# Second attention on eight Trainium2 cores: the mask products of two key-major tiles placed together

## The chip, the cores and the metric

The kernel runs as one program on the 8 cores of one Trainium2 chip. Each core has a TensorE (PE) for matrix products, a VectorE (DVE), a ScalarE (ACT), a GpSimd (POOL), and a SyncE (SP) that issues most transfers. Every engine works through its own list of instructions in order and waits on semaphores for the others. The metric is the device time of the slowest core in microseconds (us); lower is better.

## What is computed

The reference is two transformer layers whose normalisations are modulated by a conditioning vector (adaLN). Layer 0 has a small attention (8 heads) and a routed low-rank FFN, layer 1 has a causal attention with 32 query heads over 8 key/value heads of 16 dimensions, and a second FFN with expert weights. The change touches the second attention alone:

```python
q = (x @ wq).reshape(b, s, 32, 16)
k = jnp.repeat((x @ wk).reshape(b, s, 8, 16), 4, axis=2)
v = jnp.repeat((x @ wv).reshape(b, s, 8, 16), 4, axis=2)
scores = jnp.einsum('bihd,bjhd->bhij', q, k) * SCALE
scores = jnp.where(causal, scores, jnp.finfo(scores.dtype).min)
attn = jax.nn.softmax(scores, axis=-1)
out = jnp.einsum('bhij,bjhd->bihd', attn, v)
return out.reshape(b, s, 512) @ wo
```

The batch has 4 samples of 512 tokens. Two cores share a sample: each owns 256 of its queries and sees all 512 keys.

## The kernel before

The second attention works on scores twice. The **query-major** products (jobs `x1.0` to `x1.47`, banks X0 and X1 in turn, line 1530) have queries on the partitions. VectorE adds the mask and takes row maxima from them (line 1073). The maxima are turned onto key-major rows by four transposes (`maxima_turned1`, job `mx1.g.pr`, bank T, line 1538), and ScalarE copies them into rows 96 to 127 of `QS` (line 647), so that the next product subtracts each query's maximum.

The **key-major** products (jobs `e1.0` to `e1.47`, called units or tiles below, banks K0, K1 and K2 in turn, line 1549) have keys on the partitions. Each K/V head has six, of 512, 384, 512, 384, 512 and 256 columns (`KM1`). Onto the first block of each product a second product adds the causal mask: identity (bf16) times `maskk`, 128 columns or twice 128 (line 1551). Only this mask product raises the semaphore that says that the bank is full. ScalarE then takes the exponential from the bank into `PR` (line 797), which frees the bank. A key-major tile waits for the bank of the tile three before it.

When the six exponentials of a head are there, `values1(kh)` sums values with 16 products of 32 columns of weights (line 1569). ScalarE copies the result to `raw`, `strips_turned1` transposes it (line 1578), VectorE divides it into `otok`, and for every second head `values_turned1` transposes that (line 1587).

What sets the order is written by hand. TensorE runs a loop over the tiles `u` = 0 to 47: tile `u` with its mask, then the query-major products that are due (up to `ahead1(u)`; the last ones come at tile 27), then at `u % 6 == 1` `values1`, at `u % 6 == 4` `strips_turned1`, at `u % 12 == 6` `values_turned1`, then what the table `BETWEEN1` lists for this `u`. ScalarE runs its own loop over the same `u`: the exponential of tile `u`, then its part of what `BETWEEN1` lists for `u`, then at `u % 6 == 2` the copy to `raw`:

```python
BETWEEN1 = [(0, "q", 2), (1, "mx", 0, 1), (1, "q", 3), (4, "sk", 1, 2), (5, "sq", 2, 0), (6, "sq", 2, 1),
            (8, "mx", 1, 0), (9, "sk", 1, 3), (10, "mx", 1, 1), (11, "sq", 3, 0), (12, "sq", 3, 1),
            (20, "mx", 2, 0), (22, "mx", 2, 1), (25, "ms", 5), (32, "mx", 3, 0), (34, "mx", 3, 1)]
```

Here `sk` and `sq` are the stacks of keys and queries for the next step (TensorE lines 1189 and 1192, then ScalarE copies to `KS`, line 652, or `QS`, line 647), and `mx` is the turning of maxima. All of `sk`, `sq`, `mx` and `ms` go through the one bank T: on TensorE each waits until ScalarE has copied the one before it out of T.

Of the kernel before, what the change touches and what calls it, by code (L numbers as in the profile page):

```python
# [22 lines left out]
P = 128  # L23
D = 512
N = 512
TT = N // P
CH = D // P
OWN = P // 2
# [25 lines left out]
KW = [NQ - OWN * kt for kt in range(TT)]  # L54
# [3 lines left out]
KM1 = [(0, 0, 1), (1, 0, 1), (0, 1, 1), (1, 1, 1), (2, 0, 2), (3, 0, 2)]  # L58
# [96 lines left out]
def ahead1(unit):  # L155
    return min(STEPS * len(QM1), 10 + 4 * (unit + 1), 12 + unit + unit // 3)
# [9 lines left out]
def build(nc, t):  # L166
    with ExitStack() as ctx:
        def sb(name, shape, dt=F32):
            return ctx.enter_context(nc.sbuf_tensor(name, shape, dt))
# [11 lines left out]
        QS = sb("QS", [P, STEPS, REP // 2, TT, 2 * OWN], F32R)  # L181
        KS = sb("KS", [P, KV, N], F32R)
# [33 lines left out]
        maskk = sb("maskk", [P, P], BF16)  # L216
        ident = sb("ident", [P, P])
        identb = sb("identb", [P, P], BF16)
# [89 lines left out]
        def bank(job):  # L308
            return ps[JOBS[job][0]]

        def free(eng, job):

            b, _, r, _ = JOBS[job]
            if r:
                eng.wait_ge(read[b], r)

        def filled(eng, job):

            b, n, _, _ = JOBS[job]
            eng.wait_ge(full[b], n + 1)  # L320

        def drained(eng, job, short=0):

            b, _, _, r = JOBS[job]
            eng.wait_ge(read[b], r - short)

        def fill(job):
            return full[JOBS[job][0]]
# [275 lines left out]
        def between(table, unit, steps):  # L604

            for at, what, *which in table:
                if at == unit:
                    steps[what](*which)
# [515 lines left out]
        def _(pe):  # L1124
# [226 lines left out]
            for i in range(2):  # L1351
                job = f"tr0.{i}"
# [8 lines left out]
                for q in (2 * i, 2 * i + 1):  # L1361
                    job = f"y0.{q}"
# [157 lines left out]
            def query_major1(n):  # L1520
                g, (pr, tq, ks) = n // nq, QM1[n % nq]
                job = f"x1.{n}"
                if n % nq == 0:
                    drained(pe, f"sk1.{g}")
                    drained(pe, f"sq1.{g}.0")
                elif n % nq == nq // 2:
                    drained(pe, f"sq1.{g}.1")
                free(pe, job)
                w = (tq + 1) * P
                pe.matmul(bank(job)[:, 0:len(ks) * w].rearrange("p (k n) -> p k n", k=len(ks)), QS[0:STACK, g, pr, tq, :],  # L1530
                          KS[0:STACK, 2 * g + ks[0]:2 * g + ks[0] + len(ks), 0:w], start=True, stop=True).then_inc(fill(job), 1)

            def maxima_turned1(g, pr):
# [4 lines left out]
                    mm = pe.transpose(bank(job)[:, tq * P:(tq + 1) * P], mpad[:, pr, tq * JW:tq * JW + P], ident[:, :])  # L1538
                mm.then_inc(fill(job), 1)

            def key_major1(n):
                g, kh = n // nk, n // len(KM1)
                kt, pr, n_pr = KM1[n % len(KM1)]
                job = f"e1.{n}"
                if n % nk in (0, 2):
                    drained(pe, f"mx1.{g}.{pr}")
                free(pe, job)
                dst = bank(job)[:, 0:n_pr * 2 * KW[kt]].rearrange("p (r t n) -> p r t n", r=n_pr, n=2 * OWN)
                pe.matmul(dst, KS[:, kh, kt * P:(kt + 1) * P], QS[:, g, pr:pr + n_pr, kt:TT, :], start=True, stop=False)  # L1549

                pe.matmul(dst[:, :, 0, :], identb[:, :], maskk[:, None, :].to_broadcast([P, n_pr, 2 * OWN]),  # L1551
                          start=False, stop=True).then_inc(fill(job), 1)

            def values1(kh, kts):

                if kh == 0 and kts[0] == 0:
                    drained(pe, "v1")
                    pe.wait_ge(s_init, 14)
                job = f"pv1.{kh}"
                if kts[0] == 0:  # L1560
                    free(pe, job)
                drained(pe, f"e1.{kh * len(KM1) + max(n for n, (block, _, _) in enumerate(KM1) if block in kts)}")
                for kt in kts:
                    at = PAD + (kt * KV + kh) * STRIP
                    for r in range(REP):
                        o = KOFF[kt] + r // 2 * 2 * KW[kt]
                        own = PR[:, kh % 2, o:o + 2 * KW[kt]].rearrange("p (t a n) -> p t a n", a=2, n=OWN)[:, :, r % 2, :]
                        dst = bank(job)[r * STRIP:(r + 1) * STRIP, kt * OWN:NQ].rearrange("p (t n) -> p t n", n=OWN)
                        mm = pe.matmul(dst, vals[:, at:at + STRIP], own, start=(kt == 0), stop=(kt == TT - 1))  # L1569
                if kts[-1] == TT - 1:  # L1570
                    mm.then_inc(fill(job), 1)

            def strips_turned1(kh):

                job = f"pk1.{kh}"
                free(pe, job)
                for u in range(UT):
                    mm = pe.transpose(bank(job)[:, NQ + u * P:NQ + (u + 1) * P], raw[:, kh % 2, u * P:(u + 1) * P], ident[:, :])
                mm.then_inc(fill(job), 1)

            def values_turned1(g):

                job = f"tr1.{g}"
                free(pe, job)
                drained(pe, f"pk1.{2 * g}")
                for u in range(UT):
                    mm = pe.transpose(bank(job)[:, u * P:(u + 1) * P], otok[:, u, g * P:(g + 1) * P], ident[:, :])  # L1587
                mm.then_inc(fill(job), 1)
# [19 lines left out]
            pe.wait_ge(s_const, 7)  # L1608
            for u in range(UNITS1):
                key_major1(u)  # L1610
                for n in range(ahead1(u - 1), ahead1(u)):
                    query_major1(n)
                if u >= 7 and u % len(KM1) == 1:
                    values1((u - 7) // len(KM1), range(TT))
                if u >= 10 and u % len(KM1) == 4:
                    strips_turned1((u - 10) // len(KM1))
                if u >= 18 and u % (2 * len(KM1)) == 6:
                    values_turned1((u - 18) // (2 * len(KM1)))
                between(BETWEEN1, u, {"ms": mod_sums, "mx": maxima_turned1, "q": queries1,
                                      "sk": key_stack, "sq": query_stack1})  # L1620
# [33 lines left out]
            for c in range(CH):  # L1654
                for k, (hi, a) in enumerate(((h3R, a_hi[1]), (h3R, a_lo[1]), (h3L, a_hi[1]))):
                    mm = pe.matmul(bank("ar1")[:, 0:NQ], a[:, c, :], hi[:, c, 0:NQ], start=(c == 0 and k == 0),  # L1656
                                   stop=(c == CH - 1 and k == 2))
# [85 lines left out]
```

## Time and profile before

| | |
|---|---|
| median of 3 runs | 214.97 us (214.71 to 216.89) |
| profiled execution | 215.59 us; its slowest core (core 5) spans 213.5 us |
| spans of the 8 cores | 209.8 to 213.5 us |
| PE busy | 191.5 us (90%), 1402 products and 1402 weight loads |
| DVE busy | 114.9 us (54%) |
| ACT busy | 91.9 us (43%) |
| POOL busy | 79.9 us (37%) |
| L797, 48 exponentials of the second attention | 24.0 us, mean 527 ns; 14.5 us idle ahead of them for L1551 |
| L1549, 48 key-major products | 18.8 us, mean 415 ns |
| L1551, 48 mask products | 11.9 us, mean 247 ns |
| L1530, 48 query-major products | 21.4 us, mean 467 ns |

The second attention's key-major loop runs from about 125 to 185 us of the span. "PE" is the matrix product, "PEld" the weight load ahead of it. Products are pipelined: one starts while the one before it is still ending, so the distance between two starts says what a product costs in a run of products, and its duration says when its result is there. An arrow in a row names the instruction whose end released the one that waited.

### The profile page before, as it was taken

The page shows a single profiled execution, that of the slowest core. Times are in us where ns is not written, and L with a number is a line of the kernel's source. Part 1 is how long each engine was busy: PE and PEld are TensorE (multiplying, and loading weights), DVE is VectorE, ACT ScalarE, POOL GpSimd, SP SyncE. Part 2 cuts the span into 40 slices and gives each one's busy share as a digit, 9 for nine tenths or more (in the row PEclk, how much of TensorE's full clock was granted, in tenths as well). Part 3 has the DMA queues.
Part 4 walks back from the last instruction along what each step waited for, and adds up shares of the span by engine and source line. Part 5 has one row for each costly group of instructions (what it writes and reads, how often), then busy time and mean ns, then how long its engine had stood idle before and what let it go on. Part 6 is the DMA issues. An engine that isn't in the chain of part 4 may idle for free. (4 is left out here: it accounts for less than half of the span.)

```text
span 213.5 us, 3785 instructions; the slowest of 8 cores (209.8 to 213.5 us)
## 1 busy us (share of the span) xinstructions
PE 191.5 (90%) x1402; PEld 132.1 (62%) x1402; DVE 114.9 (54%) x343; ACT 91.9 (43%) x177; POOL 79.9 (37%) x110
## 2 busy tenths in 40 slices
PE   3698999899989999988997899789898889899994
PEld 3655675456444688766976676566465556548781
DVE  1622388877404895898603674665866400057342
ACT  3824287557771322102125334775553677401110
POOL 7610000603999364043200003329999800313400
PEclk9969999999999999999999589999999999999999
DMA  6998996009999940901473000074000300000002
GB/s 134 276 303 302 281 340 216 12 11 249 326 285 183 243 143 23 361 8 52 98 253 144 0 0 3 1 201 143 5 0 3 80 21 3 0 0 3 0 0 98
DMA packets 13907, 25.64 MB, mean 120 GB/s; under 512 B 2029, under 2 KB 5121, under 8 KB 13890
## 3 DMA queue, kind: packets, MB, share of 16 engines
q1 hardware_dynamic: 13578, 25.39, 40.2%
q8 instruction: 11, 0.18, 0.3%
q10 hardware_dynamic: 312, 0.02, 0.1%
q14 instruction: 6, 0.05, 0.1%
HBM read 24.34 MB, written 0.54 MB: 117 GB/s over the span
## 5 line engine op out<-in xcount | busy, mean ns | idle before, releaser
L797 ACT ACTIVATE PR<-K 128x512 f32<-128x512 f32 (+2 forms) x48 | 24.0, 527 | 14.7 <-PE K L1551 14.5
L1530 PE MATMUL X<-KS,QS 96*128 96x512 f32 (+2 forms) x48 | 21.4, 467 | 4.0 <-DVE mpad L1073 2.9
L942 DVE TENSOR_REDUCE mpad<-X 128x1 f32<-128x512 f32 x32 | 20.3, 683 | 4.6 <-PE X L1229 4.5
L701 ACT ACTIVATE PR<-K 128x512 f32<-128x512 f32 x32 | 17.7, 602 | 6.3 <-PE K L1247 5.7
L1073 DVE CUSTOM_DVE_ANT_0 war<-X,maskq 128x128 f32<-128x128 f32 (+2 forms) x32 | 14.0, 455 | 10.8 <-PE X L1530 10.6
L1073 DVE CUSTOM_DVE_ANT_0 wqk<-X,maskq 128x256 f32<-128x256 f32 (+2 forms) x32 | 16.1, 522 | 6.5 <-PE X L1530 6.4
L1549 PE MATMUL K<-QS,KS 128*128 128x512 f32 (+2 forms) x48 | 18.8, 415 | 0.0
L1530 PEld LDWEIGHTS X<-KS,QS 96*128 96x128 f32 x48 | 9.8, 210 | 8.4 <-DVE mpad L1073 6.9
L1247 PE MATMUL K<-QS,KS 128*128 128x512 f32 x32 | 13.2, 442 | 0.6 <-ACT PR L701 0.6
L1161 PE MATMUL K<-ident 128*128 128x128 f32 x52 | 10.0, 358 | 3.4 <-POOL mpad L479 3.4
L515 POOL TENSOR_TENSOR wbase<-wbase,gate 128x512 f32<-128x512 f32 x8 | 10.0, 1274 | 7.8 <-DMA gate<-mod_rows 7.8
L647 ACT ACTIVATE QS<-T 32x512 fp32r<-32x512 f32 (+1 forms) x17 | 10.0, 591 | 6.3 <-PE T L1538 2.2
L1229 PE MATMUL X<-KS,QS 96*128 96x512 f32 x32 | 12.2, 410 | 0.1
L1161 PEld LDWEIGHTS K<-ident 128*128 128x128 f32 x52 | 9.0, 261 | 5.1 <-POOL mpad L479 3.4
L1551 PE MATMUL K<-maskk,identb 128*128 128x128 bf16 (+1 forms) x48 | 11.9, 247 | 0.0
L505 POOL TENSOR_SCALAR otok<-raw 128x256 f32<-128x256 f32 x1 | 1.1, 1097 | 27.1 <-ACT raw L620 27.1
L505 POOL TENSOR_SCALAR hT<-wv 128x256 f32<-128x256 f32 x1 | 1.1, 1082 | 26.6 <-PE X L1482 26.6
L491 POOL TENSOR_TENSOR rstd<-vareps,half 128x1 f32<-128x1 f32 x14 | 10.4, 742 | 1.2 <-POOL vareps L489 0.2
L1549 PEld LDWEIGHTS K<-QS,KS 128*128 128x128 f32 x48 | 9.2, 191 | 1.4 <-issue 0.7
L525 POOL TENSOR_TENSOR w_lo<-wbase,w_hi 128x512 fp32r<-128x512 f32 x8 | 10.0, 1273 | 0.0
L557 POOL TENSOR_TENSOR x<-x,gbias 128x512 f32<-128x512 f32 x4 | 5.2, 1293 | 12.4 <-DVE oT L1014 8.6
L489 POOL TENSOR_TENSOR vareps<-mv,epscol 128x1 f32<-128x1 f32 x14 | 2.7, 189 | 18.9 <-DVE mv L832 18.8
(286 smaller groups left out, 444.9 us busy)
## 6 DMA issues: line engine op xcount, KB each, us to landing
wmod<-in_wmod SPq DMA_DIRECT2D x10, 1024.0 KB, 10.9
wmod<-in_wmod SPq DMA_DIRECT2D x4, 512.0 KB, 9.2
wmod<-mod_rows SPq DMA_DIRECT2D x3, 512.0 KB, 4.1
x<-in_x SPq DMA_DIRECT2D x4, 256.0 KB, 4.9
wbase<-in_wbase SPq DMA_DIRECT2D x1, 1024.0 KB, 10.9
gate<-mod_rows SPq DMA_DIRECT2D x2, 512.0 KB, 6.1
wq<-in_wq SPq DMA_DIRECT2D x1, 1024.0 KB, 15.6
wo<-in_wo SPq DMA_DIRECT2D x4, 256.0 KB, 13.6
```

The source lines that it names most:

```text
L491: gp.tensor_tensor(rstd[:, q:q + 1], vareps[:, q:q + 1], half[:, :], ALU.pow).then_inc(s_rstd, 1)
L515: gp.tensor_tensor(w, w, gate[0:w.shape[0], which, :], ALU.mult).then_inc(s, 1)
L701: act.activation(pr_slots[:, u % PR_SLOTS, :], bank(f"e0.{u}")[:, :], ACT.Exp).then_inc(drain(f"e0.{u}"), 1)
L797: act.activation(PR[:, kh % 2, o:o + w], bank(f"e1.{u}")[:, 0:w], ACT.Exp, scale=HD1 ** -0.5)\
L942: dve.tensor_reduce(maxima_of(s % 2, 0)[:, qt, k:k + 1], bank(job)[:, :], AX.X, ALU.max).then_inc(drain(job), 1)
L1073: dve.tensor_tensor_reduce(out=junk[n % 2][:, o:o + w], in0=bank(job)[:, o:o + w], in1=maskq[:, N - w:N], scale=1.0, scalar=-BIG, op0=ALU. ...
L1161: pe.matmul(bank(job)[:, 0:P], ident[:, :], ident[:, :], start=True, stop=True)
L1229: pe.matmul(bank(job)[:, :], QS0[0:STACK, h // 2, qt * P:(qt + 1) * P], KS[0:STACK, h, :], start=True, stop=True).then_inc(fill(job), 1)
L1247: pe.matmul(bank(job)[:, :], KS[:, h, kt * P:(kt + 1) * P], QS0[:, h // 2, :], start=True, stop=True)\
L1530: pe.matmul(bank(job)[:, 0:len(ks) * w].rearrange("p (k n) -> p k n", k=len(ks)), QS[0:STACK, g, pr, tq, :], KS[0:STACK, 2 * g + ks[0]:2 * ...
L1549: pe.matmul(dst, KS[:, kh, kt * P:(kt + 1) * P], QS[:, g, pr:pr + n_pr, kt:TT, :], start=True, stop=False)
L1551: pe.matmul(dst[:, :, 0, :], identb[:, :], maskk[:, None, :].to_broadcast([P, n_pr, 2 * OWN]), start=False, stop=True).then_inc(fill(job), 1)
```

## The change

The mask product leaves `key_major1` and becomes a function `masked1`. Tiles 0 and 1 are as before. From tile 2 on, an even tile's mask is not issued behind its own product but in the next turn of the loop, behind the odd tile's product, directly ahead of the odd tile's mask. What stands between the two tiles (query-major products, strips and values turned, the items of `BETWEEN1` for the even tile) is now issued ahead of the even tile's mask. ScalarE's and VectorE's lists are the same as before, no product is added or dropped, and the semaphores are raised by the same products.

```diff
+            def keys_of(n):
+
+                kt, _, n_pr = KM1[n % len(KM1)]
+                return bank(f"e1.{n}")[:, 0:n_pr * 2 * KW[kt]].rearrange("p (r t n) -> p r t n", r=n_pr, n=2 * OWN)
+
             def key_major1(n):
                 g, kh = n // nk, n // len(KM1)
                 kt, pr, n_pr = KM1[n % len(KM1)]
@@
                 free(pe, job)
-                dst = bank(job)[:, 0:n_pr * 2 * KW[kt]].rearrange("p (r t n) -> p r t n", r=n_pr, n=2 * OWN)
-                pe.matmul(dst, KS[:, kh, kt * P:(kt + 1) * P], QS[:, g, pr:pr + n_pr, kt:TT, :], start=True, stop=False)
-
-                pe.matmul(dst[:, :, 0, :], identb[:, :], maskk[:, None, :].to_broadcast([P, n_pr, 2 * OWN]),
-                          start=False, stop=True).then_inc(fill(job), 1)
+                pe.matmul(keys_of(n), KS[:, kh, kt * P:(kt + 1) * P], QS[:, g, pr:pr + n_pr, kt:TT, :], start=True, stop=False)
+
+            def masked1(n):
+                n_pr = KM1[n % len(KM1)][2]
+                pe.matmul(keys_of(n)[:, :, 0, :], identb[:, :], maskk[:, None, :].to_broadcast([P, n_pr, 2 * OWN]),
+                          start=False, stop=True).then_inc(fill(f"e1.{n}"), 1)
@@
             for u in range(UNITS1):
                 key_major1(u)
+                if u < 2:
+                    masked1(u)
+                elif u % 2:
+                    masked1(u - 1)
+                    masked1(u)
                 for n in range(ahead1(u - 1), ahead1(u)):
                     query_major1(n)
```

TensorE's list around tiles 10 and 11, before. `K<-QS,KS` is a key-major product (512 columns is tile 10, 256 is tile 11), `K<-maskk,identb` its mask, `X<-KS,QS` a query-major product, `A<-ident,raw` the strips turned, `T<-ident,mpad` the maxima turned, `T<-hTR,pick` the first product of a query stack:

```order
L1549 MATMUL K<-QS,KS 128x512
L1551 MATMUL K<-maskk,identb 128x2x128
L1530 MATMUL X<-KS,QS 128x512
L1578 MATMUL A<-ident,raw 128x128 x2
L1538 MATMUL T<-ident,mpad 128x128 x4
L1549 MATMUL K<-QS,KS 128x256
L1551 MATMUL K<-maskk,identb 128x256
L1530 MATMUL X<-KS,QS 128x512
L1189 MATMUL T<-hTR,pick 96x256
```

and after the change:

```order
L1553 MATMUL K<-QS,KS 128x512
L1530 MATMUL X<-KS,QS 128x512
L1584 MATMUL A<-ident,raw 128x128 x2
L1538 MATMUL T<-ident,mpad 128x128 x4
L1553 MATMUL K<-QS,KS 128x256
L1557 MATMUL K<-maskk,identb 128x2x128
L1557 MATMUL K<-maskk,identb 128x256
L1530 MATMUL X<-KS,QS 128x512
L1189 MATMUL T<-hTR,pick 96x256
```

Tile 10's mask has moved behind a query-major product, two strips, four transposes and tile 11's product.

TensorE's list for the last four tiles (44 to 47), before; `X<-PR,vals` is the first of the value sums of the last head:

```order
L1549 MATMUL K<-QS,KS 128x512
L1551 MATMUL K<-maskk,identb 128x128
L1549 MATMUL K<-QS,KS 128x384
L1551 MATMUL K<-maskk,identb 128x128
L1549 MATMUL K<-QS,KS 128x512
L1551 MATMUL K<-maskk,identb 128x2x128
L1578 MATMUL A<-ident,raw 128x128 x2
L1549 MATMUL K<-QS,KS 128x256
L1551 MATMUL K<-maskk,identb 128x256
L1569 MATMUL X<-PR,vals 32x256 x4
```

and after:

```order
L1553 MATMUL K<-QS,KS 128x512
L1553 MATMUL K<-QS,KS 128x384
L1557 MATMUL K<-maskk,identb 128x128 x2
L1553 MATMUL K<-QS,KS 128x512
L1584 MATMUL A<-ident,raw 128x128 x2
L1553 MATMUL K<-QS,KS 128x256
L1557 MATMUL K<-maskk,identb 128x2x128
L1557 MATMUL K<-maskk,identb 128x256
L1575 MATMUL X<-PR,vals 32x256 x4
```

Tile 44's mask has moved behind tile 45's product, and tile 46's behind the two strips and tile 47's product. In the changed file the same products have line numbers that are higher by 4 to 6.

## Rows read from the trace of the kernel before

**Rows 1.** Chain that ended last, tiles 32 to 37: start us, us, what

```profile
172.10 0.47 ACT PR L797
...
172.72 0.59 ACT QS L647
...
174.68 0.56 ACT QS L647
...
175.30 0.39 ACT PR L797
...
175.83 1.29 PE X L1569 x32
```

**Rows 2.** Stretches: us, busy PE PEld DVE ACT POOL, PEclk, DMA share, GB/s

```profile
115.00:118.00 3.00, 1.86 (x10) 1.25 (x10) 1.09 (x3) 1.09 (x3) 0.00 (x0) 1.00 0.01 5
118.00:121.00 3.00, 2.62 (x7) 1.86 (x8) 2.07 (x8) 0.43 (x1) 0.00 (x0) 0.51 0.00 0
142.00:150.00 8.00, 7.27 (x67) 4.87 (x65) 4.96 (x25) 5.65 (x12) 6.97 (x8) 1.00 0.51 168
```

**Rows 3.** Timeline, tiles 44 to 47: start us, us, engine, line [idle before <-releaser]

```profile
181.49 0.50 PE L1549 MATMUL K<-QS,KS 128*128 128x512 f32 x1
181.83 0.10 PEld L1551 LDWEIGHTS K<-maskk,identb 128*128 128x128 bf16 x1 [0.15 <-issue]
...
181.83 0.20 PEld L1549 LDWEIGHTS K<-QS,KS 128*128 128x128 f32 x1
181.87 0.42 PE L1549 MATMUL K<-QS,KS 128*128 128x384 f32 x1
182.10 0.60 ACT L797 ACTIVATE PR<-K 128x512 f32<-128x512 f32 x1 [0.96 <-PE K L1551]
...
182.59 0.38 ACT L647 ACTIVATE raw<-A 128x256 f32<-128x256 f32 x1
...
183.03 0.44 PE L1578 MATMUL A<-ident,raw 128*128 128x128 f32 x2 [0.26 <-ACT raw L647]
...
183.43 0.28 PE L1551 MATMUL K<-maskk,identb 128*128 128x256 bf16 x1
...
184.28 1.29 PE L1569 MATMUL X<-PR,vals 128*32 128x256 f32 x32 [0.56 <-ACT PR L797]
```

**Rows 4.** Timeline, a 384-column tile behind a query-major product (tile 15)

```profile
149.52 0.34 PE L1549 MATMUL K<-QS,KS 128*128 128x384 f32 x1
149.70 0.23 PE L1551 MATMUL K<-maskk,identb 128*128 128x128 bf16 x1
```

**Rows 5.** Timeline, tile 5's mask, key copies, first product of the query stack

```profile
134.58 0.28 PE L1551 MATMUL K<-maskk,identb 128*128 128x256 bf16 x1
...
134.66 1.26 ACT L652 ACTIVATE KS<-T,consts 96x512 fp32r<-96x512 f32 x2 [0.63 <-PE T L1192]
...
135.97 0.36 PE L1189 MATMUL T<-hTR,pick 128*96 128x256 f32 x1 [0.98 <-ACT KS L652]
```

**Rows 6.** Timeline, tile 9's mask and the first product of the key stack

```profile
141.02 0.23 PE L1551 MATMUL K<-maskk,identb 128*128 128x128 bf16 x1
...
141.68 0.48 PE L1189 MATMUL T<-hTR,pick 128*96 128x512 f32 x1
```

**Rows 7.** Timeline, tile 11's mask and the first product of the query stack

```profile
144.42 0.28 PE L1551 MATMUL K<-maskk,identb 128*128 128x256 bf16 x1
...
145.14 0.36 PE L1189 MATMUL T<-hTR,pick 128*96 128x256 f32 x1 [0.20 <-ACT QS L647]
```

**Rows 8.** Timeline, the masks of tiles 33 and 35

```profile
172.52 0.23 PE L1551 MATMUL K<-maskk,identb 128*128 128x128 bf16 x1
...
174.61 0.28 PE L1551 MATMUL K<-maskk,identb 128*128 128x256 bf16 x1
```

**Rows 9.** Timeline, tile 38's product and the value sums of the head before

```profile
177.05 0.50 PE L1549 MATMUL K<-QS,KS 128*128 128x512 f32 x1
...
180.27 1.29 PE L1569 MATMUL A<-PR,vals 128*32 128x256 f32 x32
```

## The prediction

> **What bounds the kernel now.** I read the chain that ended last first, then the stretches, then the timeline around the places where the order changes. The chain says what the end waits for. Between tiles 32 and 37 it doesn't stay on TensorE: it goes from an exponential of ScalarE (172.10) to the copy of turned maxima (172.72), over raw, strips and transposes to the next copy of maxima (174.68), to tile 35's exponential (175.30), and only then to the value sums (175.83) [rows 1]. So once the query-major products have run out, what counts is how soon ScalarE gets each tile. The stretches show the earlier part: TensorE is busy 7.27 of 8 us between 142 and 150, ScalarE 5.65 and VectorE 4.96 [rows 2]. There TensorE is nearly the bound, and idles where it waits for a copy by ScalarE: 0.98 us before the query stack at tile 5 and 0.20 at tile 11 [rows 5, 7]. In the last head it waits 0.26 us for raw and 0.56 us for an exponential [rows 3].
>
> **What TensorE gains.** A 384-column product lasts 0.34 us behind a query-major product [rows 4] and 0.42 us behind a mask [rows 3]: the 0.20 us load of its weights does not fit behind so short a product, and costs 0.08 us. From a mask's start to the next product's start are 0.04 us (181.83 to 181.87) [rows 3]. A mask on its own thus costs 0.12 us. Of two masks together the second keeps this price; the first costs the step to the second alone. No row shows a mask behind a mask. The step is at least the 0.04 us above and at most about the 0.10 us of the mask's own weight load. A pair saves 0.02 to 0.08 us, and 23 pairs 0.5 to 1.8 us if all of it counted. Much of it falls just ahead of a wait, where it is lost; I count 0.25 us.
>
> The Trainium skill (TensorE: Matmul & The Clock Gate, LDWEIGHTS) puts a weight load at columns / 1.2, an estimate of 0.107 us for 128 columns. The row has 0.20 us for the product's weights and 0.10 us for the bf16 mask's, so the measurement decides for the first. By the page's figure less would be left uncovered behind a mask and the gain would be nearer to nothing; the sum below doesn't use it.
>
> **What ScalarE loses: the rule.** ScalarE's list is unchanged and in order. An even tile's exponential now waits for a mask that comes one turn later, and everything behind it in ScalarE's list waits with it: the copies of stacks and maxima out of bank T and the copy to raw. On TensorE the next user of T, the strips and the value sums wait for those. The prices are these. An exponential starts 0.27 us behind its mask's start (181.83 to 182.10) [rows 3]; for the wider masks, which last 0.28 instead of 0.23 us [rows 6, 7], I take 0.32. A 512-column exponential holds ScalarE 0.49 us (182.10 to 182.59) [rows 3] up to 0.62 us (172.10 to 172.72) [rows 1] before the next item. A copy of maxima lasts 0.59 us [rows 1], and TensorE goes on 0.06 us after a copy's end (182.97 to 183.03) [rows 3]. I put the even mask where the odd one stands now, less up to 0.12 us for the mask that is gone in front of it.
>
> **Early waits, added one to another, since bank T is used in turn.**
> - Tile 4 to 5. Tile 4's mask comes at about 134.50 instead of well before; its exponential at 134.82; the two key copies, which took 1.26 us from 134.66 [rows 5], start at 135.31 to 135.44, and the query stack, at 135.97 now, at 136.63 to 136.76. That is 0.66 to 0.79 us later; I take 0.7.
> - Tile 8 to 9. Mask 8 at 140.90 (141.02 less 0.12) [rows 6], exponential 141.17, copy of maxima 141.66 to 141.79, its end 142.25 to 142.38, key stack at 142.31 to 142.44 instead of 141.68: 0.63 to 0.76; I take 0.7.
> - Tile 10 to 11. Mask 10 at 144.42 [rows 7], exponential 144.74, copy 145.23 to 145.36, query stack at 145.88 to 146.01 instead of 145.14: 0.74 to 0.87; I take 0.8.
>
> VectorE runs in this part with less than two thirds of the time busy (4.96 of 8 us) [rows 2], so later query-major products are not caught up by it. At tiles 2, 6, 12, 14 and 16 to 31 an even tile has nothing behind it on ScalarE that TensorE needs at once; I put them at nothing, covered by the query-major products or value sums issued in between. Where that cover fails, as perhaps with the strips at tile 22, the price is a few tenths and lies inside the range.
>
> **Late waits.** Here nothing stands between the tiles that would hide it.
> - Tiles 32 to 35. Mask 32 comes at 172.40 (172.52 less 0.12) [rows 8], its exponential at 172.67 instead of 172.10: 0.57 us later. The chain carries that over maxima, raw and strips to tile 35's product, whose mask goes from 174.61 to 175.18 [rows 8]. Mask 34 stands just ahead, at 175.1; exponential 34 at 175.42; the copy of maxima at 175.91 to 176.04; exponential 35 (0.49 to 0.62 later) at 176.40 to 176.66; it lasts 0.39 and the value sums follow 0.14 later [rows 1]: 176.93 to 177.19 instead of 175.83. That is 1.1 to 1.36 us; I take 1.2.
> - Head 7 (tiles 44 to 47), from the start of tile 44's product. Tile 45's product starts at 0.34, its mask's place is 0.18 later [rows 4], so mask 44 comes at 0.52 instead of 0.34 [rows 3]; exponential 0.79, raw 1.28, end 1.66, strips 1.72 (1.54 now). Tile 47's mask is 0.40 behind the strips (183.03 to 183.43) [rows 3]: mask 46 at 2.1, exponential 46 at 2.42, exponential 47 at 2.91 to 3.04, its end 0.39 and the sums 0.14 later [rows 1]: 3.44 to 3.57. Now it is 2.79 (181.49 to 184.28) [rows 3]: 0.65 to 0.78; I take 0.7.
> - Head 6 (tiles 38 to 43) has the same shape and a floor of 3.44 to 3.57 as well; now it takes 3.22 (177.05 to 180.27) [rows 9]: 0.22 to 0.35; I take 0.25.
>
> What lies behind the last value sums (projection, normalisation, FFN) starts later by the same amount and finds nothing that would give it back. GpSimd's last split waits for tile 47's mask and moves with it.
>
> **Sum.** 0.7 + 0.7 + 0.8 + 1.2 + 0.7 + 0.25 = 4.35 us of waits, less 0.25 us: 4.1 us. On the profiled execution (215.59 us, span 213.5) that is 219.7; on the median of the runs shown (214.97, 0.6 lower) 219.1 us, which I forecast. The lower ends of all waits give 4.0 us, less all of 1.8 us: 2.2; the upper ends give 4.9 with no gain. The forecast's own range is 217.2 to 219.9.
>
> **Rivals.**
> - The clock falls once more (0.10). Between 115 and 118 TensorE was busy 1.86 of 3 us, and in the next three the granted clock was 0.51, the lower of its two levels (1.2 instead of 2.4 GHz) [rows 2]. The 7.27 us of work between 142 and 150 will spread over some 10 us, with holes of half a microsecond to one, near that share. At half the clock the 2.62 us busy in a 3 us stretch are 1.3 us too many, once or twice: 5.4 to 6.7 us in all, 220.4 to 221.7. Against it: the holes are shorter than the work between them. The Trainium skill (TensorE: Matmul & The Clock Gate, What's actually happening) says that the throttled state is the default and activity releases it; the trace agrees.
> - The early waits are absorbed (0.15): VectorE or the banks X turn out to set the pace there, and the products shifted within a turn fill the holes. Then 2.15 us of late waits less 0.25 remain: 1.9 us, 216.9 us. For it: VectorE is near TensorE's pace for some heads. Against it: the waits on bank T stop TensorE itself.
> - TensorE's gain rules (0.05). If the mask's weights, being the same, cost the second time as little as the 0.04 us step, and ScalarE's items turn out to be served in time, 23 pairs give 0.5 to 1.8 us: 213.2 to 214.5, faster. It decides once the waits add up to less than the gain, that is under 1.8 us; the last heads alone have 2.15, and ScalarE idles 0.96 us before exponential 44 already [rows 3].
> - Gain and waits cancel (0.04): about 215.
>
> The forecast itself has 0.66. A measurement of this kernel tells about 1% (2.15 us) from no change. Slower by over 1%: the forecast, the clock, and less than half of the absorbed case, 0.83. Within 1%: 0.14. Faster by over 1%: 0.03. The range, 216.9 to 221.3 us, reaches from the absorbed case to most of the clock case.
>
> **What would show it.** Right: exponentials in pairs 0.5 us apart; the first stack product at tile 5 waiting some 1.6 us for `KS`, that at tile 9 about 0.8 and at tile 11 about 1.0 for `QS`; the value sums of the last two heads 3.4 to 3.6 us behind their head's second third (tile 38 and tile 44); the idle time ahead of L797 well over 14 us; mask starts in pairs 0.04 to 0.10 us apart. Wrong: waits at these places as short as before, VectorE waits that shrink by what ScalarE's grow, or a half-clock stretch behind 140 us.

## The result, and the profile after

The changed kernel is slower: over five runs each the ratio to the kernel before is 1.033, with a 95% interval of 1.026 to 1.041. On 215.2 us that is 7.1 us (5.5 to 8.8). The profiled execution took 222.67 us with a span of 220.6 us, against 215.59 and 213.5 us. The medians are further apart (231.8 against 215.21 us) because in three of the five executions one die ran at a lower granted clock; the ratio leaves those out, and every number below is from other executions or from cores of a die that ran undisturbed. The forecast was 219.1 us and the range ended at 221.3 us: the sign was right, and the size lay outside. (215.2 us and the 214.97 us ahead of the prediction are medians of five and of three executions of the same kernel.)

The page of the kernel after, its head and the costliest groups that bear on the loop (columns as in the page of before):

```profile
span 220.6 us, 3785 instructions; the slowest of 8 cores (215.7 to 220.6 us)
PE 193.6 (88%) x1402; PEld 134.0 (61%) x1402; DVE 115.0 (52%) x343; ACT 92.0 (42%) x177; POOL 79.9 (36%) x110
...
L797 ACT ACTIVATE PR<-K 128x512 f32<-128x512 f32 (+2 forms) x48 | 24.1, 525 | 24.2 <-PE K L1557 23.8
L1530 PE MATMUL X<-KS,QS 96*128 96x512 f32 (+2 forms) x48 | 21.4, 470 | 4.4 <-DVE mpad L1073 3.4
...
L1553 PE MATMUL K<-QS,KS 128*128 128x512 f32 (+2 forms) x48 | 19.8, 425 | 0.4 <-ACT PR L797 0.3
```

The exponentials L797 are the same 48, but they are now ahead of 24.2 us of idle time, nearly all of it ended by a mask product (L1557). What matters is whom that holds up. TensorE's waits on core 0 between 120 and 190 us, in the waits view (what waits, for what: us in total, times, longest):

```profile
PE X L1530 <- DVE mpad L1073: 3.1, 9, 0.7
PE A L1584 <- ACT raw L647: 2.1, 3, 1.4
PE T L1189 <- ACT QS L647: 1.8, 2, 1.0
PE T L1189 <- ACT KS L652: 1.6, 1, 1.6
PE X L1575 <- ACT PR L797: 1.5, 2, 0.9
PE T L1538 <- ACT KS L652: 0.8, 1, 0.8
PE X L1593 <- DVE otok L964: 0.7, 1, 0.7
PE X L1584 <- ACT raw L647: 0.6, 1, 0.6
PE K L1553 <- ACT PR L797: 0.3, 1, 0.3
```

The stack products (L1189) wait 3.4 us for ScalarE's copies, where before it was 1.2 us (0.98 at tile 5 and 0.20 at tile 11) [rows 5, 7]. The single places, in the timeline of the same core (start, us, instruction, idle time before it and what ended it):

```profile
128.65 0.28 PE L1557 MATMUL K<-maskk,identb 128*128 128x128 bf16 x2
128.91 0.98 ACT L797 ACTIVATE PR<-K 128x512 f32<-128x512 f32 x2
...
133.63 0.36 PE L1189 MATMUL T<-hTR,pick 128*96 128x256 f32 x1 [1.60 <-ACT KS L652]
...
140.10 0.47 PE L1189 MATMUL T<-hTR,pick 128*96 128x512 f32 x1 [0.84 <-ACT QS L647]
...
142.24 0.30 PE L1538 MATMUL T<-ident,mpad 128*128 128x128 f32 x1 [0.76 <-ACT KS L652]
...
174.10 0.44 PE L1584 MATMUL A<-ident,raw 128*128 128x128 f32 x2 [1.37 <-ACT raw L647]
...
174.93 0.39 PE L1557 MATMUL K<-maskk,identb 128*128 128x256 bf16 x2
...
175.25 0.60 ACT L797 ACTIVATE PR<-K 128x512 f32<-128x512 f32 x1 [0.83 <-PE K L1557]
175.88 0.59 ACT L647 ACTIVATE QS<-T 32x512 fp32r<-32x512 f32 x1
175.90 0.44 PE L1553 MATMUL K<-QS,KS 128*128 128x384 f32 x1 [0.34 <-ACT PR L797]
176.49 0.87 ACT L797 ACTIVATE PR<-K 128x256 f32<-128x256 f32 x2
...
177.02 1.29 PE L1575 MATMUL X<-PR,vals 128*32 128x256 f32 x32 [0.54 <-ACT PR L797]
178.24 0.68 PE L1553 MATMUL K<-QS,KS 128*128 128x512 f32 x2
...
181.82 1.29 PE L1575 MATMUL A<-PR,vals 128*32 128x256 f32 x32
```

The first two rows are a pair: two masks in 0.28 us, and two exponentials in 0.98 us, so 0.5 us apart. At tile 5 the stack waits 1.60 us, at tile 9 it waits 0.84, and the longer of the two waits for `QS` in the waits view, 1.0 us, is the one at tile 11. The value sums of head 6 start 3.58 us behind tile 38's product (181.82 less 178.24), where it was 3.22 [rows 9]; those of head 7 start 3.45 us behind tile 44's, where it was 2.79 [rows 3]. These are the signs that the prediction named. It also named one against itself, and that one is there too. The stretches of core 1, the slowest (columns: us, busy time of PE, PEld, DVE, ACT and POOL, granted clock, DMA share, GB/s), and then of core 5:

```profile
141.80:145.20 3.40, 1.81 (x10) 1.15 (x9) 2.23 (x12) 2.98 (x6) 3.04 (x3) 0.99 0.97 336
145.20:152.00 6.80, 6.14 (x27) 4.60 (x29) 2.16 (x8) 2.85 (x6) 6.73 (x9) 0.50 0.05 15
```

```profile
130.20:133.20 3.00, 1.43 (x7) 0.93 (x7) 2.04 (x12) 1.76 (x4) 1.50 (x2) 1.00 0.01 1
133.20:136.60 3.40, 3.36 (x12) 2.85 (x12) 1.20 (x3) 0.85 (x2) 0.00 (x0) 0.50 0.56 147
140.10:143.50 3.40, 1.80 (x10) 1.30 (x10) 2.23 (x12) 2.83 (x6) 3.33 (x5) 0.99 0.23 74
143.50:150.30 6.80, 6.14 (x30) 4.39 (x32) 2.42 (x9) 3.12 (x6) 6.80 (x9) 0.50 0.00 0
```

The granted clock falls from 1.0 to 0.5, from 2.4 to 1.2 GHz, for 3.4 or 6.8 us, each time behind a stretch in which TensorE was busy about half the time (1.81 of 3.40 us, 1.43 of 3.00, 1.80 of 3.40). In this trace it happened inside the loop on cores 1, 4, 5 and 7; before, on no core between 130 and 200 us.

**Where the 7.1 us are.** The loop is cut at the starts of the products of tiles 0, 14, 26, 32, 38, 44 and of the first projection product; each entry is the difference of two starts in a timeline, on a core without a fall in the loop. What lies behind takes about 28.0 us in every kernel.

| us | 0 to 14 | 14 to 26 | 26 to 32 | 32 to 38 | 38 to 44 | 44 to projection | sum |
|---|---|---|---|---|---|---|---|
| before | 23.67 | 17.09 | 5.48 | 5.56 | 4.44 | 4.00 | 60.24 |
| after | 25.97 | 17.47 | 5.46 | 7.04 | 4.80 | 4.67 | 65.41 |
| difference | 2.30 | 0.38 | 0 | 1.48 | 0.36 | 0.67 | 5.17 |

On core 1, which has a fall of 6.8 us, tiles 0 to 14 took 27.97 us: 2.0 more. 5.2 of waits and 2.0 of clock are 7.2 us, against 7.1 measured.

The two slowest cores can be set side by side, because they come to the loop alike: both have a fall of 3.4 and one of 6.8 us ahead of it, and tile 0 starts at 125.1 us on core 1 after the change and at 125.3 us on core 5 before it. Their spans differ by 7.1 us (220.6 and 213.5). A fall in the loop counts in full only on such a late core. Core 5 of the changed kernel lost 3.4 us in two falls, more than core 1, but it had no fall ahead of the loop, started tile 0 at 121.9 us and was done after 218.7 us.

### The profile page after: what moved, and what is told of

It reads as the page before. It is cut to its first block and busy times, and to the rows that moved or that the text cites. A ratio compares the mean times of both kernels' runs of the same rounds, so it can differ in the third digit from the quotient of the medians.

```text
span 220.6 us, 3785 instructions; the slowest of 8 cores (215.7 to 220.6 us)
## 1 busy us (share of the span) xinstructions
PE 193.6 (88%) x1402; PEld 134.0 (61%) x1402; DVE 115.0 (52%) x343; ACT 92.0 (42%) x177; POOL 79.9 (36%) x110
## 5 line engine op out<-in xcount | busy, mean ns | idle before, releaser
L797 ACT ACTIVATE PR<-K 128x512 f32<-128x512 f32 (+2 forms) x48 | 24.1, 525 | 24.2 <-PE K L1557 23.8
L1553 PE MATMUL K<-QS,KS 128*128 128x512 f32 (+2 forms) x48 | 19.8, 425 | 0.4 <-ACT PR L797 0.3
L1530 PEld LDWEIGHTS X<-KS,QS 96*128 96x128 f32 x48 | 10.3, 218 | 9.9 <-DVE mpad L1073 8.3
L515 POOL TENSOR_TENSOR wo<-wo,gate 128x512 f32<-128x512 f32 (+1 forms) x5 | 6.3, 1276 | 9.0 <-DMA gate<-mod_rows 9.0
```

Source lines behind the costliest of these rows:

```text
L515: gp.tensor_tensor(w, w, gate[0:w.shape[0], which, :], ALU.mult).then_inc(s, 1)
L797: act.activation(PR[:, kh % 2, o:o + w], bank(f"e1.{u}")[:, 0:w], ACT.Exp, scale=HD1 ** -0.5)\
L1553: pe.matmul(keys_of(n), KS[:, kh, kt * P:(kt + 1) * P], QS[:, g, pr:pr + n_pr, kt:TT, :], start=True, stop=False)
```

## Experiments

Two theories stood at the start. **Waits:** the even tile's mask comes late, ScalarE's list is in order, and so the copies behind the exponential come late. **Clock:** a part of the loss is that the holes bring TensorE's clock down, which costs beside the holes. The rival of both was that something in the pairs themselves costs time (masks one behind another, bank K). In each diff the line replaced is `if u < 2:` of the changed order.

### The pairs in the late part only, and again the change

```diff
-                if u < 2:
+                paired = u >= 26
+                if not paired:
```

> Masks stand together only from tile 26 on (11 of the 23 pairs); up to tile 25 the order is that of before. Waits passed on by ScalarE's order: nothing is lost up to tile 26's product (40.7 us from tile 0's product on core 5 before), and from there to the first projection product 21.95 us instead of 19.5, so +2.5 us in all, about 217.7 us. If each pair costs the same by itself (7.1 us over 23 pairs, 0.31 us each): 3.4 us, 218.6 us, spread evenly over the eleven pairs. If the clock were the whole loss: nothing, 215.2 us.

Ratio 1.011 (1.004 to 1.017), that is 2.3 us (0.9 to 3.6). Its stages on core 0: 23.68, 17.08, 5.48, 7.04, 4.81, 4.66 us. The early ones are those of before and the late ones those of the change, to 0.01 us. The effects add up stage by stage, and the late part costs 2.51 us. Core 3 had a fall at 184.0 us, in the last stage, which took 1.1 us longer for it: the late waits can bring one too.

> The change itself, on the chip and beside the runs of the three others. Waits: tile 0 to the first projection product 65.4 us instead of 60.2 on a core without a clock fall, 1 to 2 us more for each fall of 3.4 us; in the first trace the clock fell on cores 1, 4, 5 and 7 of 8 between 133 and 152 us. Slowest core 221 to 223 us; if the falls were chance, another number of cores has them.

The change a second time: 1.035 (1.025 to 1.045), stages as in the table to 0.03 us (tiles 0 to 14 take 25.90 to 25.99 us on the cores without a fall), and falls inside the loop on cores 0, 3, 5 and 6. Four of eight again, but other ones. On core 3 (3.4 and 6.8 us) tiles 0 to 14 took 29.32 us, 3.3 more than without.

### Pairs 4/5, 8/9 and 10/11 only; then 4/5 alone; then others

```diff
+                paired = u // 2 in (2, 4, 5)
```

> Masks stand together only at tiles 4/5, 8/9 and 10/11. Waits passed on by ScalarE's order: tile 0 to tile 14 takes 25.9 us instead of 23.6 on a core whose clock doesn't fall, nothing more later, +2.3 us; some cores have a clock fall on top of 1 to 2 us each: 217.5 to 219.5 us. If each pair costs the same by itself (0.31 us): +0.9 us, 216.1 us.

Ratio 1.027 (1.018 to 1.036), 5.8 us. On the two cores without a fall tiles 0 to 14 took 26.03 us, 2.36 more than before; on the other six, with falls, 27.3 to 29.6. On the slowest core of the profiled execution, core 2, the loop is 4.5 us longer: 2.4 us of waits and 2.2 us for one fall of 6.8 us. On core 0 two falls cost 3.5 us, more than the waits do. That the rest of the 5.8 us is clock as well, in executions without a profile, fits their lower mean clocks (0.960 to 0.967 on the slowest cores) but isn't shown.

```diff
+                paired = u // 2 == 2
```

> Masks stand together only at tiles 4/5. The wait passed on by ScalarE's order: from tile 0's to tile 14's product 24.35 us instead of 23.67 on every core whose clock doesn't fall, 0.7 us in all, 215.5 us. If the two other early pairs add less than their share, this one has more than 0.7 of the 2.3 us. If one hole of 1.6 us is enough to bring the clock down: some cores have a fall between 133 and 152 us and stand at 25.3 us or more.

The pair at tile 5 costs 0.75 us on a core without a fall (24.42 against 23.67). Three cores had one: two at 3.4 us took 25.7, one at 6.8 us took 27.15. The longer fall cost 2.7 us here. A single longer hole is enough, on some cores. The profiled execution took 216.15 us, no more than the kernel before beside it (214.2 to 216.8 us); the three cores started tile 0 at 121.9 to 123.9 us, and the last core, which had no fall in the loop, at 124.3.

```diff
+                paired = 2 <= u < 26 and u // 2 not in (2, 4, 5, 11)
```

> Masks stand together only at the eight pairs before tile 26 behind whose even tile nothing on ScalarE is waited for at once (2/3, 6/7, 12/13, 14/15, 16/17, 18/19, 20/21, 24/25). Waits passed on by ScalarE's order: no loss, and at most 8 times 0.05 us of gain from the weight load that is hidden: 214.8 to 215.4 us, no clock fall between 130 and 150 us. If each pair costs the same by itself (0.31 us): +2.5 us, 217.7 us.

Eight pairs in the early part where the prediction put nothing: ratio 0.999 (0.994 to 1.003). The three among them before tile 14 make their stage 0.04 us shorter (23.63); the five from tile 14 on cost 0.27 us (17.36 against 17.09). No core had a fall in the loop. So pairs as such cost next to nothing. The 0.27 us hide a small gain and a loss at one place. Counted from tile 0, tile 22 starts 0.20 us earlier than in the kernel before and tile 23 0.22 us later (core 0 of both). In between the strips wait for raw: at tile 20 ScalarE has a copy of maxima and the copy to raw behind the exponential, and that exponential waits for the late mask.

### Which items of ScalarE's list carry the loss

```diff
+                copies_first = u in (4, 8, 10)
+                if copies_first:
+                    copies()
                 if u % len(KM1) == 0 and kh >= 2:
                     filled(act, f"pv1.{kh - 2}")
                 filled(act, f"e1.{u}")
```

The three pairs as above, and at these tiles ScalarE makes the copies to stacks and maxima ahead of the exponential (`copies()` holds the calls that stood behind it).

> The three early pairs 4/5, 8/9 and 10/11 as before, which cost 5.8 us on the slowest core; the one difference is that at tiles 4, 8 and 10 ScalarE does its copy ahead of the exponential. If the queue on ScalarE is the cause of the waits, and the waits the cause of the clock falls: tile 0 to tile 14 in 23.6 to 23.9 us on all cores, no fall between 130 and 152 us, 214.5 to 215.2 us. If the pairs cost it in another way: 218 to 220 us.

Tiles 0 to 14 took 23.9 us on core 0; the three pairs alone took 26.03 us on a core without a fall, and the kernel before 23.67. The waits view of core 0, 120 to 190 us (the added lines move the line numbers by 8; L1197 is L1189 of the change):

```profile
PE X L1538 <- DVE mpad L1081: 2.6, 7, 0.8
PE X L1583 <- ACT PR L807: 0.9, 2, 0.6
PE T L1197 <- ACT KS L652: 0.9, 1, 0.9
PE T L1546 <- ACT KS L652: 0.8, 1, 0.8
```

3.4 us of waits of the stack products have become 0.9. No core had a fall in the loop. The profiled execution took 216.9 us, more than was expected, because its slowest core had two falls of 6.8 us ahead of the loop and started tile 0 at 126.4 us; its loop took 60.42 us. The masks are where the change puts them and the loss is gone: it came from what stood behind the late exponential in ScalarE's list.

```diff
+                copies_first = u >= 2 and u % 2 == 0
```

> All 23 pairs as in the change, but for even tiles from 2 on ScalarE does its copies (stacks, maxima, raw) ahead of the exponential instead of behind it. If the loss is the copies queued behind the exponential of a tile whose mask comes late: the waits at tiles 5, 9, 11, 22 and 34 go, and with them the clock falls; what may stay is that the value sums of the last heads wait for exponentials 46 and 47, some 0.3 us each: 215.0 to 216.5 us. If the pairs themselves cost it, in TensorE or in the banks: as the change, 222 us.

All pairs, all even tiles with the copies first: 1.008 (1.003 to 1.013) instead of 1.033. The loop has 60.95 us; 5.17 of loss have become 0.7. The ratio stands for 1.6 us with an interval from 0.6 to 2.7 us, which just takes in the 0.7 us of the loop.

```diff
 # against the kernel before, whose order of TensorE stays
+                copies_first = u >= 2 and u % 2 == 0
```

> The kernel before (each mask behind its own product) with the same change to ScalarE's order: for even tiles from 2 on the copies ahead of the exponential. It tells how much of the run with pairs and copies first is the new ScalarE order by itself. If copies behind exponentials cost something before as well (the chain of before goes exponential, copy, raw, strips): 0 to 1.5 us less than before, 213.7 to 215.2 us. If a copy ahead makes the exponential late for its bank: slower by up to 1 us.

That order of ScalarE without the pairs: 1.002 (0.996 to 1.009), loop 60.26. The last two heads are 0.75 us shorter, and tiles 0 to 14 and 32 to 38 together 0.78 us longer. So in sum it isn't a gain that would hide the cost of the pairs. Stage by stage it is one in the last two heads: there the pairs with copies first take 4.35 and 4.22 us, this order without pairs 3.97 and 3.72. These 0.9 us are what the pairs still cost there. They fit value sums that wait for the late exponentials themselves, which the order of the copies can't help: on core 0 one waits 0.9 us for them.

```diff
-                key_major1(u)
                 if u < 2:
+                    key_major1(u)
                     masked1(u)
-                elif u % 2:
-                    masked1(u - 1)
+                elif u % 2 == 0:
+                    key_major1(u)
+                    key_major1(u + 1)
                     masked1(u)
+                    masked1(u + 1)
```

> Masks of a pair still stand together, but by moving the odd tile's product forward: at an even tile both products, then both masks, then what was behind the even tile. The even mask is late only by one product (0.2 to 0.4 us), the odd one is early. If lateness of the even mask behind everything in between is the cause: most of the 7 us goes, the waits at tiles 5, 9 and 11 shrink from 0.7 to 0.8 us each to 0.2 or nothing, 214.5 to 216.5 us; the odd tile's bank may have to be waited for in the last heads. If masks side by side cost it: as the change, 222 us.

Pairs again, but formed at the even tile's place by bringing the odd tile forward: the loop took 61.5 us on core 0 (up to 61.7 on others), 1.3 us more than before instead of 5.2, and no core had a fall in it. Two executions took 216.59 and 218.22 us. The delay of the even mask behind everything between the tiles is thus most of the loss. The 1.3 us that stay are of another kind: on core 0 the query-major products wait 3.8 us for VectorE's maxima, where before it was 2.5.

### The part between tiles 14 and 38

```diff
+                paired = u // 2 in (11, 16)
```

> Masks stand together only at tiles 22/23 and 32/33. If the 0.38 us of tiles 14 to 26 is the strips at tile 22 waiting for raw, which waits for tile 20's and 22's exponentials, it sits at this pair only if tile 22's own mask matters; the trace of the change puts the wait at raw behind tile 20's exponential, so pair 22/23 alone should give nothing and tile 14 to 26 stays 17.1 us. Pair 32/33: tile 32 to tile 38 takes 0.6 to 0.7 us longer than 5.56, that is 6.2 us, and the rest of the 1.48 us belongs to pair 34/35. In all 0.6 us: 215.2 us.

On core 4: pair 22/23 costs 0.11 us, pair 32/33 0.61. Of the 1.48 us between tiles 32 and 38 the other 0.87 are thus left for pairs 34/35 and 36/37 together. The timeline of the change puts them on 34/35: mask 34 stands in the pair at 174.93, exponential 34 starts at 175.25, the copy of maxima behind it at 175.88, exponential 35 at 176.49, and the value sums at 177.02 wait for that one.

### The clock by itself

The change with identity products that compute nothing anybody reads, put into the holes, so that TensorE waits busily. First 32 of them:

```diff
+            FILLED = {5: ("pv1.0", 8), 9: ("pv1.1", 6), 10: ("pv1.1", 6), 11: ("pv1.1", 8), 12: ("pv1.1", 4)}
```

> The change plus 32 identity products of 128 columns whose result is thrown away, placed in the holes of TensorE at tiles 5, 9, 10, 11 and 12 (0.11 us each, in a bank that is free there). No mask moves. If half of the loss beyond the waits is the clock that falls because of these holes: no clock fall between 130 and 152 us on any core, tile 0 to tile 14 about 26 us on all cores, slowest core 219.5 to 221 us. If the clock falls for another reason: as the change, 222 us, with the same falls; if the filler products come in the way, up to 1 us slower.

No fall between 130 and 152 us on any core (core 2 had one at 179.3), but too much filling: eight products took 1.95 us, 0.24 us each and twice what was reckoned with, and tiles 0 to 14 took 27.7 to 27.8 us everywhere. Ratio 1.035 (1.025 to 1.045). Then 16, directly ahead of what waits:

```diff
+            FILLED = {5: ("pv1.0", 5), 9: ("pv1.1", 3), 10: ("pv1.1", 3), 11: ("pv1.1", 4), 12: ("pv1.1", 1)}
+                if u in FILLED:
+                    keep_clock(*FILLED[u])
```

> The change plus 16 identity products, half as many as in the first filled run, where each took 0.28 us and not 0.11, and now all directly ahead of the instruction that waits. If the clock fell because of the holes: no fall between 130 and 152 us on any core, tile 0 to tile 14 in 26.0 to 26.4 us on all cores, against 25.9 to 29.4 in the change; slowest core 1 to 2 us below the change, 220 to 221.5 us. If not: falls as in the change, 222 to 224 us.

The stretch 132 to 153 us of its core 1, and below it those of cores 0, 1 and 5 of the changed kernel (columns as above):

```profile
132.00:153.00 21.00, 19.29 (x170) 14.90 (x170) 11.90 (x55) 12.16 (x24) 13.02 (x14) 1.00 0.34 89
```

```profile
132.00:153.00 21.00, 15.79 (x138) 10.97 (x137) 11.88 (x56) 12.86 (x26) 14.71 (x15) 1.00 0.28 89
132.00:153.00 21.00, 16.48 (x128) 11.80 (x128) 10.99 (x49) 11.52 (x23) 13.44 (x15) 0.84 0.32 88
132.00:153.00 21.00, 17.38 (x127) 12.82 (x127) 8.92 (x44) 11.21 (x24) 15.06 (x15) 0.76 0.28 88
```

With the holes filled the clock stays at 1.00 on all eight cores between 132 and 153 us, and tiles 0 to 14 take 25.9 to 26.0 us on all of them, the time of the change's cores without a fall. The copies come as late as in the change and the falls are gone: the holes brought them on, not the pairs. The changed kernel's first row says that the holes don't do it on every core. The whole time did not come down: the profiled execution took 222.45 us. Core 0 had a fall at 177.9 us, and the slowest core, 4, had two of 6.8 us ahead of the loop and started tile 0 at 127.0 us; its loop took 65.35 us. What the clock in the loop is worth to the whole is therefore shown core by core and not by this kernel's time.

### A version that might beat both

In the kernel before, raw is copied behind the exponential at tiles 38 and 44, though the strips wait for raw and nothing there waits for that exponential.

```diff
+                copies_first = u in (38, 44)
```

> The kernel before with one change: at tiles 38 and 44 ScalarE copies raw ahead of the exponential instead of behind it. In the run with all copies first, tile 38 to tile 44 took 3.97 us instead of 4.44 and tile 44 to the first projection product 3.72 instead of 4.00; this keeps those 0.75 us and leaves out the even tiles 4 to 32, where that order cost as much: 0.75 us less than before, ratio 0.9965. If the order of early tiles carried the gain: no change.

> The kernel before with raw copied ahead of the exponential at tiles 38 and 44, once more. Tile 38 to the first projection product in 7.7 us instead of 8.44 on every undisturbed core, and nothing else changed: 0.75 us less, ratio 0.9965. If the time of the slowest core is set by clock falls elsewhere, the difference is hidden in their scatter of 1 to 2 us.

The loop took 59.53 and 59.51 us against 60.24, and the last two heads 3.97 and 3.72 against 4.44 and 4.00. In the timeline of the first (core 2) raw now comes ahead of four exponentials, and the strips wait for nothing:

```profile
178.84 0.39 ACT L647 ACTIVATE raw<-A 128x256 f32<-128x256 f32 x1 [0.55 <-PE A L1577]
179.26 1.75 ACT L807 ACTIVATE PR<-K 128x512 f32<-128x512 f32 x4
179.77 0.38 PE L1586 MATMUL A<-ident,raw 128*128 128x128 f32 x2
```

That is 0.75 us less. The whole times were 214.86 us once, beside 214.2 to 216.8 of the kernel before, and 213.72, 215.7 and 216.35 the second time, beside 214.91. They scatter by more than the gain, with falls of the clock ahead of the loop. A gain in the loop is shown, one in the kernel's time is not.

## Why the prediction missed, point by point

**The mechanism held.** A late even mask, an exponential that waits for it, copies queued behind, TensorE waiting for bank T, raw and the last exponentials: with the copies moved ahead, 2.36 us of the three pairs shrink to about 0.25, and all pairs cost 0.7 us of loop instead of 5.17.

**Tiles 4 to 11** (forecast 0.7, 0.7 and 0.8, together 2.2): 2.30 us with all pairs, 2.36 with these three, and 0.75 for the first by itself. These terms were right, and so the absorbed case is out: VectorE had room.

**Tiles 14 to 31** (forecast nothing): 0.38 us. 0.11 are pair 22/23; 0.27 are the other pairs from tile 14 on. The strips at tile 22, whose few tenths the prediction had allowed for, are the place. But its sentence that from tile 16 to 31 nothing that TensorE needs at once stands behind an even tile's exponential is wrong at tile 20, by `BETWEEN1` and the rule for raw.

**Tiles 32 to 35** (forecast 1.2): 1.48 us. Pair 32/33 costs 0.61, close to the 0.57 of the working, so its carrying along the chain was sound. Pair 34/35 adds 0.87, where the working has 0.53 to 0.79 and the forecast took 0.63 of it. Two items explain it. The prediction put mask 34 at 175.1, 0.08 us before the place of the odd one; here it takes that place itself, some 0.2 us behind tile 35's product as mask 35 did before, and the odd one comes behind. And from exponential 34 to the value sums it takes 1.77 us (175.25 to 177.02), the upper end of the 1.51 to 1.77 of the working, because both steps on ScalarE take over 0.6 us. Tile 37's product also waits 0.34 us for the bank that exponential 34 still reads (175.90), a wait that was not in the working; it costs nothing here, as TensorE stands idle 0.54 us more ahead of the value sums.

**Head 6 and head 7** (forecast 0.25 and 0.7): 0.36 and 0.67 us. Head 6's sums start 3.58 us behind tile 38's product, forecast 3.44 to 3.57.

**TensorE's gain** (forecast 0.25): 0.20 us at its best, up to tile 22 with eight pairs, and then lost in the wait there; in the stages 0.04 to 0.06 us are left of it. A second mask starts 0.07 us after the first in 15 of the 23 pairs, inside the 0.04 to 0.10 expected. In the eight pairs whose even mask has 256 columns it is 0.12 us, as much as a mask alone was reckoned to cost. So the 1.8 us of the upper bound were never there.

**Sum of the waits, net of the gain:** 5.2 us against 4.1. The 1.1 us too little are tiles 14 to 31 (0.38), tiles 32 to 35 (0.28), the gain (0.2), and a tenth each early and in head 6. By an estimate the kernel would have stood near 220.2 us with the clock at full speed in the loop (214.97 and 5.2): inside the range, by 1.1 us.

**The step that failed** is the clock rival with its chance of 0.10, "The clock falls once more". It held apart from the sum, as unlikely, a cost of 2.0 of the 7.1 us. The place was right (tiles 4 to 12), so was its sign, and its 1.3 us a piece were near: one fall of 3.4 us costs 1.2 to 1.4 us there, one of 6.8 us 2.0 to 2.7, and the two between 133 and 151 us on core 5 cost 3.4. What was wrong is the reason against it, "the holes are shorter than the work between them": the hole at tile 5 is 1.60 us, by the prediction's own working, and the stretch of 3.00 us around it has 1.43 us of work. And nothing in the chance speaks of eight cores, where the metric is the slowest of them. Four cores in eight fell, twice; with one pair three in eight still did. That a core which came late to the loop was among the four is, as far as is known, chance: without core 1's fall the profiled execution would have ended some 1.5 us earlier, with core 4. The falls belonged to the likeliest case and not beside it. That rival's own time, 220.4 to 221.7, came out low only by the 1.1 us that the waits were short of: 5.2 and 2.0 are 222.2 on the median. The Trainium skill (TensorE: Matmul & The Clock Gate, What's actually happening) has the throttled state as the default, left by activity; the filled holes, with 1.00 on all cores between 132 and 153 us, agree with it.

## What to carry to other kernels

When a producer is moved later, walk down the in-order list of its consumer's engine: everything queued behind the consumer moves too, and its readers pay, though the engine is idle most of the time. If the move must be made, move that list with it; here that gave back 4.5 of 5.2 us.

Then ask whether the new holes stand where TensorE was near its pace. A hole may cost a second time through the clock, on some cores only, and a kernel timed by its slowest core pays as soon as one of the cores that are late already is hit: count the cores before giving it a chance.

## What the hardware showed that was not expected

The clock fell on four cores in two traces of the same kernel, but not on the same ones, though tiles 0 to 14 took the same time to 0.1 us on the cores without a fall: cores 1, 4, 5 and 7, then 0, 3, 5 and 6. What decides between two cores is open. A fall in the loop lasted 3.4 us or 6.8 us and cost 1.1 to 1.4 or 2.0 to 2.7 us, less than half its length. TensorE is busy 3.36 of the 3.40 us of one, which fits slower work that fills time in which it would have waited at full clock.

An identity product of 128 columns in f32 stands as two instructions of 0.12 us in the trace, 0.24 us together. Eight of them, in the kernel with 32, core 5:

```profile
131.80 1.95 PE L1161 MATMUL A<-ident 128*128 128x128 f32 x16
```
